# Reordering the steps of every engine, and projecting the folded sums as one f32 copy

### What is the reference?

```python
# B 2048, 26 tables, D 64, E 128, PROJ 32
x = layer_norm(dense_t @ Wd.T, gd, bd)
y = layer_norm(jnp.einsum('bnd,ed->bne', sparse_t, Ws), gs, bs)
y = jnp.einsum('bne,pn->bep', y, Wsi)
y = layer_norm(y, gsi, bsi)
T = jnp.concatenate([x[:, None, :], jnp.swapaxes(y, 1, 2)], axis=1)      # 33 x 128
Z = jnp.einsum('bnd,bmd->bnm', T, T)
out = layer_norm(Z[:, TRIL_I, TRIL_J] @ Wl.T, gl, bl)                    # 528 -> 512, 384 used
h = jnp.concatenate([out[:, :384], r_dense_t], axis=1)
h = jnp.maximum(h @ W_top1 + b_top1, 0.0)
h = jnp.maximum(h @ W_top2 + b_top2, 0.0)
y = h @ W_top3
```

### Which lines change?

The projection of the folded sums no longer splits them: ScalarE copies the fold's PSUM bank once to an f32 tile, and TensorE multiplies it by the f32 weights, two f32 matmuls in place of six f16 ones; VectorE's `fold_lo` goes. In a step TensorE's order becomes turn, g_product, project, turn_z, gram, then the late layers and the fold (the fold first in the first quarter of a tile); before it was turn_z, turn, project, g_product, late layers, fold, gram. The scaling into `tt` moves to the start of the next step on VectorE, and gram runs two steps behind instead of one. ScalarE's and VectorE's other operations are put in a new order, and the loads of the dense input are issued behind the pairs' transfers.

```diff
@@ -49,8 +49,8 @@
 QUARTERS = TILES * NQ
 XC = 3 * P
 
-LAG_PAIRS, LAG_INTERACT, LAG_TURN, LAG_HIDDEN1, LAG_HIDDEN2 = 6, 7, 8, 9, 10
-STEPS = QUARTERS - NQ + LAG_HIDDEN2 + 1
+LAG_INTERACT, LAG_TURN, LAG_HIDDEN1, LAG_HIDDEN2, LAG_OUT = 7, 8, 9, 10, 11
+STEPS = QUARTERS - NQ + LAG_OUT + 1
 
 
 def samples_of(k):
...
@@ -164,7 +163,7 @@
         junk_x = sb("junk_x", [P, E])
         var_x, std_x, rstd_x = (sb(n, [P, 1]) for n in ("var_x", "std_x", "rstd_x"))
         x_n = sb("x_n", [P, E])
-        fold_hi, fold_lo = sb("fold_hi", [P, BS * PR], F16), sb("fold_lo", [P, BS * PR], F16)
+        folded = sb("folded", [P, BS * PR])
         square = sb("square", [P, QS, PR])
         var2, std2, rstd2 = (sb(n, [P, QS]) for n in ("var2", "std2", "rstd2"))
         tt = [sb(f"tt{n}", [P, P, TC]) for n in range(2)]
...
@@ -241,11 +240,6 @@
 
             for q in range(QUARTERS):
                 i, u = divmod(q, NQ)
-                if u == 0 and i + 2 < TILES:
-
-                    sp.wait_ge(x_made, i + 1)
-                    sp.wait_ge(dense_split, i + 1)
-                    sp.dma_start(dense_in[i % 2][:], dense_tiles[:, :, samples(i + 2)]).then_inc(dense_got[i % 2], 16)
 
                 await_(sp, pairs_out, i - 1)
                 sp.wait_ge(gram_out, q + 1)
...
@@ -255,6 +249,11 @@
                 for r in range(4):
                     sp.dma_start(pairs[i % 2][PR * r:PR * (r + 1), :, u * GQ:(u + 1) * GQ, :].rearrange("p j g k -> p j (g k)"),
                                  bounce[i % 2, u, :, :, r, :].rearrange("j p x -> p j x")).then_inc(regrouped[i % 2], 16)
+                if u == 0 and i + 2 < TILES:
+
+                    sp.wait_ge(x_made, i + 1)
+                    sp.wait_ge(dense_split, i + 1)
+                    sp.dma_start(dense_in[i % 2][:], dense_tiles[:, :, samples(i + 2)]).then_inc(dense_got[i % 2], 16)
 
             sp.wait_ge(yv_out, TILES - 1)
             early = (TILES - 1) * P
...
@@ -344,8 +343,7 @@
             def project(q):
                 pe.wait_ge(fold_out, q + 1)
                 await_(pe, norm_done, q)
-                terms = [(bs_rows, wsum_rows[:].rearrange("p s q -> p (s q)")), (wg_hi, fold_hi[:]),
-                         (wg_lo, fold_hi[:]), (wg_hi, fold_lo[:])]
+                terms = [(bs_rows, wsum_rows[:].rearrange("p s q -> p (s q)")), (wg_sb, folded[:])]
                 for n, (w, f) in enumerate(terms):
                     for h in range(2):
                         rows = slice(h * D, (h + 1) * D)
...
@@ -411,30 +409,21 @@
                                    start=(k == 0), stop=(k == KH2 - 1))
                 mm.then_inc(yv_done, 1)
 
-            for q in range(STEPS):
-                if (i := late_tile(q, LAG_TURN)) is not None:
-                    turn_z(i)
-                if q < QUARTERS:
-                    turn(q)
-                if q == 1:
-                    pe.wait_ge(s_bias, 1)
-                if 1 <= q <= QUARTERS:
-                    project(q - 1)
-                if q < QUARTERS:
-                    g_product(q)
-                if q == 1:
-                    pe.wait_ge(s_mix_ready, 1)
-                    pe.wait_ge(s_wl, 16)
-                    for k in range(RK):
-                        mm = pe.matmul(gram_bank[1][:], mix_w[:, k, :], wl_sb[:, k, :], start=(k == 0), stop=(k == QK))
-                    mm.then_inc(s_mix_ps, 1)
-                    pe.wait_ge(s_w1, 16)
-                    pe.wait_ge(s_pack_c, 16)
-                    for m in range(KH1):
-                        for k in range(KO):
-                            mm = pe.matmul(tower_bank[:, m:m + 1], w1_sb[:, k, m * P:(m + 1) * P], bl_sb[:, k:k + 1],
-                                           start=(k == 0), stop=(k == KO - 1))
-                    mm.then_inc(s_b1_ps, 1)
+            def setup_products():
...
+            def late_layers(q):
                 if (i := late_tile(q, LAG_INTERACT)) is not None:
                     if i == 0:
                         pe.wait_ge(s_w1_ready, 1)
...
@@ -450,14 +439,34 @@
                     if i == 0:
                         pe.wait_ge(s_w2, 16)
                     hidden2(i)
+
+            for q in range(STEPS):
+                m = q % NQ
+                if q < QUARTERS:
+                    turn(q)
+                    g_product(q)
+                if 1 <= q <= QUARTERS:
+                    if q == 1:
+                        pe.wait_ge(s_bias, 1)
+                    project(q - 1)
+                if (i := late_tile(q, LAG_TURN)) is not None:
+                    turn_z(i)
+                if 2 <= q < QUARTERS + 2:
+                    if q == 3:
+                        pe.wait_ge(s_wl_ready, 1)
+                    gram(q - 2)
+                if q == 1:
+                    setup_products()
+
+                folds_first = m == 0 or q == QUARTERS - 1
+                if not folds_first:
+                    late_layers(q)
                 if q < QUARTERS:
                     if q == 0:
                         pe.wait_ge(s_fold_ready, 1)
                     fold(q)
-                if 1 <= q <= QUARTERS:
-                    if q == 2:
-                        pe.wait_ge(s_wl_ready, 1)
-                    gram(q - 1)
+                if folds_first:
+                    late_layers(q)
                 if (i := late_tile(q, LAG_HIDDEN2)) is not None:
                     last_layer(i)
 
...
@@ -512,8 +521,21 @@
                     turn_out(q)
                 if m == 1 and i + 1 < TILES:
                     x_root(i + 1)
-                if 2 <= q < QUARTERS + 2:
-                    gram_copy(q - 2)
+                if (t := late_tile(q, LAG_OUT)) is not None:
+                    act.wait_ge(yv_done, t + 1)
+                    act.activation(y_all[0:1, samples(t)].rearrange("o (g j) -> o j g", j=4),
+                                   tower_bank[0:1, H2:H2 + P].rearrange("o (j g) -> o j g", j=4),
+                                   ACT.Copy).then_inc(yv_out, 1)
+                if (t := late_tile(q, LAG_TURN)) is not None:
+                    act.wait_ge(z_rstd, t + 1)
+                    act.activation(z_n[:], tower_bank[:, 0:OU], ACT.Copy, scale=rstd3[:]).then_inc(z_scaled, 1)
+                if (t := late_tile(q, LAG_INTERACT)) is not None:
+                    act.wait_ge(regrouped[t % 2], 256 * (t // 2 + 1))
+                    await_(act, z_done, t)
+                    act.activation(pairs_hi[:], pairs[t % 2][:], ACT.Copy).then_inc(pairs_high, 1)
+                if q < QUARTERS:
+                    act.wait_ge(var1_done, q + 1)
+                    sqrt(std1[:, chunks_of(m), :], var1[:, chunks_of(m), :], 1.0, std1_done)
                 if (t := late_tile(q, LAG_TURN)) is not None:
                     act.wait_ge(zt_done, t + 1)
                     act.activation(z_hi[:].rearrange("p k b -> p (k b)"), tower_bank[:, 0:OU],
...
@@ -524,49 +546,36 @@
                     act.activation(square[:].rearrange("p s q -> p (s q)"), y_banks[:], ACT.Square).then_inc(sq_done, 1)
                 if m == 1 and i + 1 < TILES:
                     x_scale(i + 1)
-                if q < QUARTERS:
-                    act.wait_ge(var1_done, q + 1)
-                    sqrt(std1[:, chunks_of(m), :], var1[:, chunks_of(m), :], 1.0, std1_done)
-                if 1 <= q <= QUARTERS:
-                    act.wait_ge(var_done, q)
-                    sqrt(std2[:], var2[:], 1.0 / PR, std_done)
-                if m == 0 and i < TILES:
+                if 2 <= q < QUARTERS + 2:
+                    gram_copy(q - 2)
+                if (t := late_tile(q, LAG_HIDDEN1)) is not None:
+                    act.wait_ge(h1_done, t + 1)
+                    for n in range(KH1):
+                        ins = act.activation(h1_t[:, n, :], tower_bank[:, n * P:(n + 1) * P], ACT.Relu,
+                                             bias=b1_sb[:, n:n + 1], scale=1.0 / UP)
+                    ins.then_inc(h1_out, 1)
+                if m == 2 and i < TILES:
                     act.wait_ge(dense_got[i % 2], 16 * (i // 2 + 1))
                     act.activation(by_residue(dense_hi[:, :, samples(i)]), from_sample(dense_in[i % 2][:]),
                                    ACT.Copy).then_inc(dense_high, 1)
-                if (t := late_tile(q, LAG_PAIRS)) is not None:
-                    act.wait_ge(regrouped[t % 2], 256 * (t // 2 + 1))
-                    await_(act, z_done, t)
-                    act.activation(pairs_hi[:], pairs[t % 2][:], ACT.Copy).then_inc(pairs_high, 1)
                 if (t := late_tile(q, LAG_HIDDEN2)) is not None:
                     act.wait_ge(h2_done, t + 1)
                     for n in range(KH2):
                         ins = act.activation(h2_t[:, n, :], tower_bank[:, n * P:(n + 1) * P], ACT.Relu,
                                              bias=b2_sb[:, n:n + 1])
                     ins.then_inc(h2_out, 1)
+                if 1 <= q <= QUARTERS:
+                    act.wait_ge(var_done, q)
```

(132 more changed lines are left out.)

### What did one profiled run look like?

How to read it: one execution, slowest core, us unless ns; L and a number is a source line. 1 busy time by engine, 2 the same in 40 slices (tenths; PEclk the granted TensorE clock), 3 DMA queues, 4 the chain that set the end, 5 groups by cost and what they waited for, 6 DMA issues and landing times.

```text
span 622.9 us, 18902 instructions
## 1 busy us (share of the span) xinstructions
PE 487.2 (78%) x7943; PEld 366.3 (59%) x7943; DVE 436.9 (70%) x737; ACT 291.2 (47%) x743; POOL 406.3 (65%) x420
## 2 busy tenths in 40 slices
PE   1546767878798878788787889787887878897865
PEld 0424555666666566666666666666666666666554
DVE  3586785778777777777787777777777777777720
ACT  1211633555555544555545545444555455454522
POOL 5787777777777777777777777777777777300000
PEclk9978776999999998999999999989999999999988
DMA  8112122232322222232223222222322222211100
GB/s 298 30 24 37 36 49 46 43 57 50 58 46 56 43 59 49 45 57 44 59 48 60 47 55 49 53 49 44 57 45 56 51 58 45 41 21 23 23 17 1
DMA packets 64983, 31.59 MB, mean 51 GB/s; under 512 B 45058, under 2 KB 57603, under 8 KB 64644
## 3 DMA queue, kind: packets, MB, share of 16 engines
q0 software_dynamic: 13312, 13.66, 12.6%
q1 hardware_dynamic: 51156, 13.73, 10.5%
q10 hardware_dynamic: 432, 3.01, 1.2%
HBM read 25.10 MB, written 5.25 MB: 49 GB/s over the span
## 4 chain that ended last, share of the span: by engine, by line
DVE 43%; PE 36%; issue 11%; ACT 7%; DMA 2%; SPq 0%; ACTq 0%
DVE tt L723 11%; PE gram_bank L363 8%; PE y_banks L352 6%; DVE prod L697 5%; DVE var L703 5%; PE prod_bank L328 5%; DVE var L708 5%; PE turn_bank L316 5%; DVE gram_s L687 4%; DVE emb_n L714 3%; PE tower_bank L375 3%; PE fold_bank L339 3%; DVE rstd L720 3%; DVE rstd L711 2%; ACT gram_s L504 2%
## 5 line engine op out<-in xcount | busy, mean ns | idle before, releaser
L278 POOL DMA_INDIRECT emb<-in_table,ids_sb x390 | 376.7, 966 | 118.9 <-issue 118.3
L339 PE MATMUL fold_bank<-fold_w,emb_n 128*128 128x192 f32 (+4 forms) x512 | 91.7, 324 | 85.2 <-DVE emb_n L714 85.2
L339 PEld LDWEIGHTS fold_bank<-fold_w,emb_n 128*128 128x128 f32 x512 | 80.0, 199 | 98.4 <-DVE emb_n L714 95.2
L687 DVE COPY_PREDICATED gram_s<-first_sb,gram_bank 128x128 f32<-128x128 int32 x64 | 45.4, 709 | 96.8 <-ACT gram_s L506 96.7
L471 ACT ACTIVATE std<-var,eps 128x32 f32<-128x32 f32 (+2 forms) x128 | 39.6, 309 | 114.8 <-DVE var L703 65.4
L723 DVE TENSOR_TENSOR tt<-y_banks,rstd 128x1024 f32<-128x1024 f32 x64 | 78.4, 1225 | 2.2
L708 DVE TENSOR_REDUCE var<-square 128x32 f32<-128x1024 f32 x64 | 77.2, 1207 | 0.9 <-ACT square L524 0.9
L555 ACT ACTIVATE fold_hi<-fold_bank 128x512 f16<-128x512 f32 x64 | 38.2, 597 | 78.5 <-PE fold_bank L339 77.1
L524 ACT ACTIVATE square<-y_banks 128x1024 f32<-128x1024 f32 x64 | 65.8, 1029 | 8.4 <-PE y_banks L352 8.2
L328 PEld LDWEIGHTS prod_bank<-gram_w,emb_t 128*128 128x128 f32 x416 | 52.0, 193 | 29.5 <-ACT emb_t L496 26.8
L328 PE MATMUL prod_bank<-gram_w,emb_t 128*128 128x128 f32 x416 | 64.3, 294 | 1.5 <-DVE tt L623 1.3
(11 more groups left out here) (136 smaller groups left out, 923.6 us busy)
## 6 DMA issues: line engine op xcount, KB each, us to landing
emb<-in_table,ids_sb POOLq DMA_INDIRECT x390
bounce<-gram_s SPq DMA_DIRECT2D x64, 80.0 KB
pairs<-bounce SPq DMA_DIRECT2D x256, 20.0 KB
dense_in<-in_dense_t SPq DMA_DIRECT2D x16, 128.0 KB
wl_sb<-in_wl ACTq DMA_DIRECT2D x1, 1280.0 KB, 7.0
w_sb<-in_w ACTq DMA_DIRECT2D x1, 1280.0 KB, 10.6
w_sb<-in_w SPq DMA_DIRECT2D x1, 512.0 KB, 11.2
emb<-in_table,first_sb POOLq DMA_INDIRECT x26
```

The source lines that it names most:

```text
L278: pool.indirect_dma_start(emb[i % 2][:, k, h, :], None, table[:, :], bass.IndirectOffsetOnAxis(ap=at, axis=0)).then_inc(gathered[i % 2][m] ...
L339: mm = pe.matmul(fold_bank[:, c * PR:(c + width) * PR], merged(emb_n[:, k:k + 1, :, :]), fold_w[:, k, s0:s0 + width, :].rearrange("p s q - ...
L687: dve.copy_predicated(gram_s[:, u, :, :, 0:QK].rearrange("p r g k -> p g k r"), take_upper.rearrange("p (k r) -> p k r", r=4).unsqueeze(1) ...
```

### How long did it take before?

| | us |
|---|---|
| median of 3 runs | 625.54 (625.07 to 627.33) |
| the profiled execution's own time | 624.84 |
| its span in the profile | 622.9 |
| TensorE matmul busy | 487.2 (78%) |
| VectorE busy | 436.9 (70%) |
| ScalarE busy | 291.2 (47%) |
| GpSimd busy (issuing gathers) | 406.3 (65%) |

### Faster or slower?

New time over old: 0.951, so faster.

The kernel takes 598.12 us after the change (median, 590.64 to 600.01) against 626.02 us before in the same comparison (625.07 to 627.33): ratio 0.951, 95% interval 0.942 to 0.960. The profiled execution took 600.01 us, its span is 598.1 us at a mean granted TensorE clock of 0.983; it is the longest of the four. The shortest, 590.64 us, was granted 0.994.

The account below looks back on a forecast made before the run. The prediction took a loop through TensorE and VectorE, with TensorE waiting for emb_n before the fold, as the bound; -5.3 + 3.5 + 0.9 = -0.9 us per tile, 14 us over 16 tiles, gave 612 us, 8 in 10 between 594 and 632.

Parts of the forecast that it names:

- The order and the fold's wait: TensorE before the fold: project and gram cover VectorE's way to emb_n, saving nearly all of 5.3 us per tile.
- The stop between turn and g_product: TensorE, each step: project no longer covers ScalarE's copy; about 0.7 us per step, more after interact, some 3.5 per tile.
- The f32 project: TensorE's project: 1.1 to 1.3 us against 0.97 if half-height products overlap; costs 0.5 to 1.3 per tile, say 0.9.
- the strongest way to the other side: Project's f32 halves run one after the other: 0.85 us more per step, about 666 us; half hidden, 640; slower overall 0.22.
- The sum of the steady state: Per tile: -5.3 + 3.5 + 0.9 = -0.9 us, 14 us over 16 tiles.
- start and tail stay about as they are: Before and after the steady-state tiles: no change in time was put in.
- losing fold_lo is worth nothing: VectorE loses 0.69 us per step but then has slack, so this was given no gain.

### Why the prediction had the direction and half of the size

The main cause of the measured gain (626.02 to 598.12 us) is the new order of TensorE's work, and at the start the loss of fold_lo beside it. In the steady state the order covers VectorE's way to emb_n with TensorE's work: 34.0 us per tile became 33.1, 11 us over the 13 tiles measured, and with the order alone it is 33.1 too. The start gives 15.7 us more, read at the squaring of step 8 (a step is one quarter of a tile, counted from 0). By step 2, 7.4 of them are won: with fold_lo goes a wait of VectorE that held up one-time setup work. From step 2 to step 8, 8.3 are won, 6.4 of them with the order alone: it removes a wait for emb_n that was longer there than later. The prediction had the steady state and nothing of the start.

- **The order and the fold's wait: right in kind, too evenly spread.** It was argued that project and gram between g_product and the fold would cover nearly all of TensorE's wait for emb_n. The wait fell from 85.2 to 6.0 us. But the 5.3 us per tile that were put in are 85.2 over 16 tiles, and 23.4 of the 85.2 lay in front of step 8. In the 13 tiles behind it the wait was 4.6 us per tile, and 4.4 of it went.
- **The stop between turn and g_product: right.** Put at 3.5 us per tile; the idle time before g_product, 62.1 us over 16 tiles, is 3.9, and 3.7 in the 13 tiles. Its long part is where it was expected, in the step behind interact.
- **The f32 project: right.** Put at 0.5 to 1.3 us per tile if the two half-height products overlap; project went from 0.97 to 1.18 us, 0.84 per tile. They do overlap, so the strongest way to the other side, 666 us, fell. The Trainium skill says that matmuls on different row groups run at the same time ("TensorE: Matmul & The Clock Gate", Part 3); the trace agrees for f32: both halves, 512 columns each, are through in 0.95 us, where the fold takes 1.25 us for 608 columns of full height. In the old order, where project lies on the chain of waits, the f32 copy alone made the kernel slower (641.94 us, 13.6 more than before).
- **The sum of the steady state: right in number, partly by luck.** -0.9 us per tile was forecast and -0.85 measured. In the 13 tiles the three terms of the sum measured -4.4, +3.7 and +0.8, which leaves nothing. The gain came of what was not in the sum: gram's wait for tt went (6.3 us, -0.5 per tile), and the two tiles that ran at a granted 0.95 before, and took 35.3 us, ran at full clock after (-0.2). The last -0.2 stays open.
- **What failed: "start and tail stay about as they are", a term put at nothing.** The tail did stay (2 us longer); the start gave 15.7 us, more than the whole forecast. Its two parts follow.
- **By step 2: the setup behind fold_lo (7.4 us).** It was said that losing fold_lo is worth nothing since VectorE has slack. But VectorE takes its instructions in the order written, and in steps 0 and 1 its setup stood behind fold_lo, which waits for the fold and ScalarE's copy. In step 1 that fold in turn stood on TensorE behind the setup's own products. So the setup ran as one chain through three engines, and scaled wl_sb at 52.7 us instead of 43.9. The Trainium skill states the rule: the queue of VectorE is strictly first in, first out ("PSUM — Partial Sum Buffer", Engine vs sequencer instructions). The kernel after the change with only these two waits put back bears it out: it took 606.99 us (0.971 of the kernel before, against 0.951), with step 2 and step 8 10.8 us later. The new order with the f16 split won some 4 us more against the kernel before when the setup was written ahead of fold_lo. In the old order the f32 copy alone won 5.3 us by step 2 and 4.5 by step 8; in the new order the same copy moves step 8 by 14.0, from 122.7 to 108.7. There the scaling into tt stands behind the setup too, and with the order alone project once waited 4.7 us for it. In the steady state the loss of fold_lo was not worth nothing either: with the order alone, fold_lo included, TensorE waited 10.9 us more over the 13 tiles for VectorE (tt and emb_n), 0.84 per tile, which is just what the shorter f16 project saved.
- **From step 2 to step 8: the order (8.3 us).** 57.7 us became 49.4; at the steady rate only 1.3 would be won in these six steps. In the old order the late layers stand between g_product and the fold, and in the first steps there are none: TensorE waited 14.6 us for emb_n in this stretch, after the change 0.6. With the order alone the stretch took 51.4 us, with the two waits put back 49.4, with the f32 copy alone 58.5.
- **The clock of the start: not foreseen, and a part of both.** Before, TensorE was granted 0.75 of its full clock from 38 to 106 us, alternating between 1.2 and 2.4 GHz (0.50 from 40 to 44 us, behind 8 us of idle in front of the setup's products, and 1.00 from 46 to 58), with 3 to 6 us of idle in front of each of five folds; after, 0.92. Filling the idle time of the kernel before raised this to 0.95 and brought step 8 forward by 7.1 us (619.24 us in all); its stretch from step 2 to 8 took 53.1 us, still 3.7 more than after. The shares can't be added: less waiting also leaves TensorE less idle, and with the two waits put back the clock of the stage fell to 0.82. How the 15.7 us divide between the waits and the clock that goes with them stays open.

The time of 598 us lay inside the range of 594 to 632, but the gain of 28 us was twice the 14 forecast, because a term of its size, the start, was not in the sum at all.

### What carries over to other kernels?

An operation removed from an in-order engine can be worth more than its duration: the wait in front of it goes too, for everything written behind it, and that counts where another engine waits for what stands there. Where an engine has slack in the steady state, look at what else stands behind that wait in the first steps: one-time setup there is a candidate to stand ahead of the loop's waits (about 4 us here). Price the first steps apart from the steady state: a wait's total divided by the tiles hides that a quarter of it lies in the first two tiles, where the work that later covers it is missing, and the clock is another there. A reordering and an operand's format can each lose or win little alone (0.971 and 1.018) and still give 0.951 together.

### What did the runs show of the hardware?

- The two halves of the array's rows overlap in f32 as in f16. The four f32 instructions of a project (two for each half of 64 rows, 512 columns each) hand over to gram in 0.95 us, in the kernel after the change:

```profile
306.27 1.02 PE L350 MATMUL y_banks<-folded,wg_sb 64*128 64x512 f32 x4
307.22 0.74 PE L361 MATMUL gram_bank<-tt 128*32 128x34 f32 x62
```

  A fold's 608 columns of full height take 1.25 us; at that rate the two halves one after the other would take 2.1 us (an estimate, 1,024 columns at 1.25 us for 608). A pair of f16 halves hands over in 0.22 us, as does one full-height f16 product of 512 columns in interact.
- A longer project in the old order came with a lower clock, which cost more than the project: with the f32 copy alone a tile took 34.3 us at full clock and 37.2 us at a granted 0.91, and the mean clock of the execution was 0.938 against 0.962 before. That the longer project is what lowers the clock is not shown.
- A higher granted clock is not time won one for one: filled idle time took it from 0.75 to 0.95 over 68 us, worth 13.6 us of full clock (an estimate, 68 times 0.20; the fillers' own time on TensorE is not taken off), and 7.1 us came of it.
